# Quantising the gate and up weights one slot later in an eight-core transformer block

### What does this kernel compute?

```python
def fp4_quant_dequant(x):          # blocks of 16 along the last dimension
    scale = jnp.maximum(jnp.max(jnp.abs(xb), axis=-1, keepdims=True) / 6.0, 1e-12)
    idx = jnp.searchsorted(_MID, jnp.abs(xb / scale))
    return (_GRID[idx] * jnp.sign(xb) * scale).reshape(shape)
def fp4_linear(x, w):
    return jnp.einsum('bsk,nk->bsn', fp4_quant_dequant(x), fp4_quant_dequant(w))
...
x = L0_attn_x                                        # (4, 2048, 256)
sa, ca, ga, sb, cb, gb = ...                         # from silu(c) @ wmod
h = _layernorm(x) * (1 + ca) + sa
x = x + ga * linear_attention(h)                     # causal, 16 heads of 16
h = _layernorm(x) * (1 + cb) + sb
gate, y = fp4_linear(h, w_gate), fp4_linear(h, w_up) # 704 x 256 each
return x + gb * fp4_linear(silu(gate) * y, w_down)
```

### What was edited?

The four steps of units 0 to 5 move one slot later (unit k: scales from slot k-1 to k, division from k to k+1, rounding from k+1 to k+2, multiplying back from k+2 to k+3). The steps of units 6 to 9 stay. The transposing jobs of gate and up move from slots 4 to 9 to slots 5 to 10; those of down stay.

```diff
-SCALE_IN, DIVIDE_IN, ROUND_IN, FINISH_IN = ({k + lag: [k] for k in range(FC)} for lag in range(-1, 3))
+SCALE_IN, DIVIDE_IN, ROUND_IN, FINISH_IN = ({k + lag: [k] for k in range(FC)} for lag in range(0, 4))
 for table, slots in ((SCALE_IN, (5, 6, 8, 9)), (DIVIDE_IN, (6, 7, 9, 10)), (ROUND_IN, (8, 9, 10, 11)), (FINISH_IN, (9, 10, 11, 12))):
     for k, slot in zip(range(FC, UNITS), slots):
         table[slot] = table.get(slot, []) + [k]
 ABS_IN = dict(ROUND_IN)
 
 
-WEIGHT_JOBS_IN = {4: [("gu", 0, 0, 0)], 5: [("gu", 0, 1, 0), ("gu", 0, 0, 1)], 6: [("gu", 0, 1, 1)], 7: [("gu", 1, 0, 0)],
-                  8: [("gu", 1, 1, 0)], 9: [("gu", 1, 0, 1), ("gu", 1, 1, 1)], 11: [("wd", 0)], 13: [("wd", 1)], 14: [("wd", 2)]}
+WEIGHT_JOBS_IN = {5: [("gu", 0, 0, 0)], 6: [("gu", 0, 1, 0), ("gu", 0, 0, 1)], 7: [("gu", 0, 1, 1)], 8: [("gu", 1, 0, 0)],
+                  9: [("gu", 1, 1, 0)], 10: [("gu", 1, 0, 1), ("gu", 1, 1, 1)], 11: [("wd", 0)], 13: [("wd", 1)], 14: [("wd", 2)]}
```

### What does the profiler show before the change?

The page is one execution under the profiler, slowest core; times in us unless marked ns, Lnnn a source line. Parts: engine busy times, 40 slices in busy tenths (PEclk is TensorE's granted clock), DMA queues, the critical chain, the costliest instruction groups (busy, mean ns, idle before and its releaser), DMA issues.

```text
span 184.5 us, 3428 instructions; the slowest of 8 cores (182.1 to 184.5 us)
## 1 busy us (share of the span) xinstructions
PE 166.5 (90%) x1173; PEld 127.5 (69%) x1173; DVE 139.2 (75%) x351; ACT 101.2 (55%) x208; POOL 110.3 (60%) x161
## 2 busy tenths in 40 slices
PE   7889979579999999999999979957999999999684
PEld 7783635334677854678777768845988888889563
DVE  1917899793496892585968998599999998786940
ACT  3225979969748967482957545352443533343310
POOL 5502466399048998024592998789788775344430
PEclk9999999999999999999999999996999999999889
DMA  5899991000000000000000000000000000100000
GB/s 130 202 293 264 326 298 44 2 0 0 0 2 4 0 4 0 0 4 2 0 5 0 4 0 0 0 4 0 2 28 5 28 28 0 32 0 28 28 28 28
DMA packets 6692, 8.41 MB, mean 46 GB/s; under 512 B 530, under 2 KB 5522, under 8 KB 6676
## 3 DMA queue, kind: packets, MB, share of 16 engines
q1 hardware_dynamic: 6528, 8.19, 14.8%
q10 hardware_dynamic: 148, 0.01, 0.1%
HBM read 7.16 MB, written 1.05 MB: 44 GB/s over the span
## 4 chain that ended last, share of the span: by engine, by line
PE 55%; DVE 25%; issue 6%; DMA 4%; POOL 4%; ACT 3%; SPq 0%; POOLq 0%; DVEq 0%
PE banks L1054 8%; PE banks L888 8%; PE banks L1072 6%; DMA wmod_sb<-wmod 4%; PE banks L915 4%; PE banks L897 4%; PE banks L979 4%; PE banks L935 3%; PE banks L967 3%; DVE f_hmax L1376 2%; DVE f_h L1369 2%; PE banks L850 2%; PE banks L948 2%; PE banks L944 2%; DVE f_hs L1352 2%
## 5 line engine op out<-in xcount | busy, mean ns | idle before, releaser
L1054 PE MATMUL banks<-guH,f_xqTH 128*128 128x512 f32 (+1 forms) x48 | 19.3, 402 | 0.0
L1054 PE MATMUL banks<-guL,f_xqTH 128*128 128x512 f32 (+1 forms) x48 | 18.5, 386 | 0.0
L1054 PE MATMUL banks<-guH,f_xqTL 128*128 128x512 f32 (+1 forms) x48 | 18.4, 382 | 0.0
L1072 PE MATMUL banks<-wdH,hqTH 128*128 128x256 f32 (+1 forms) x48 | 15.7, 326 | 2.4 <-DVE hqTL L1322 2.4
L850 PE MATMUL banks<-wqkv,hT 128*128 128x512 f32 x32 | 15.6, 609 | 0.8 <-ACT hT L613 0.7
L888 PE MATMUL banks<-hT,wqkv 128*128 128x512 f32 x32 | 14.9, 602 | 1.3 <-ACT cb_row L566 0.9
L474 POOL TENSOR_TENSOR f_ha<-f_ha,f_hnsc 128x704 f32<-128x704 f32 (+2 forms) x10 | 11.4, 1148 | 7.3 <-DVE f_ha L1359 7.0
L487 POOL TENSOR_TENSOR f_hv<-f_h,f_hr 128x704 f32<-128x704 f32 (+2 forms) x10 | 11.5, 1153 | 6.1 <-DVE f_hr L1382 6.1
L1239 DVE SCALAR_TENSOR_TENSOR phiT<-banks,bqk,ex 128x512 f32<-128x512 f32 x8 | 6.0, 751 | 11.8 <-ACT ex L648 11.8
L445 POOL TENSOR_SCALAR_AFFINE_SELECT sT<-sT 128x1024 f32<-128x1024 f32 x8 | 8.7, 1092 | 9.2 <-ACT sT L685 9.2
L1072 PE MATMUL banks<-wdL,hqTH 128*128 128x256 f32 (+1 forms) x48 | 14.2, 295 | 0.0
(11 more groups left out here) (180 smaller groups left out, 508.2 us busy)
## 6 DMA issues: line engine op xcount, KB each, us to landing
X<-x_own SPq DMA_DIRECT2D x2, 512.0 KB, 13.1
wmod_sb<-wmod SPq DMA_DIRECT2D x1, 1024.0 KB, 12.8
out<-X SPq DMA_DIRECT2D x8, 128.0 KB, 1.8
raw_d<-w_down SPq DMA_DIRECT2D x1, 704.0 KB, 10.3
raw_gu<-w_gate SPq DMA_DIRECT2D x1, 640.0 KB, 10.7
raw_gu<-w_up SPq DMA_DIRECT2D x1, 640.0 KB, 10.8
phiT<-x_first SPq DMA_DIRECT2D x2, 256.0 KB, 3.1
wmod_sb<-wmod SPq DMA_DIRECT2D x1, 512.0 KB, 8.0
```

Of the source, the lines that this page charges most:

```text
L1054: last = nc.tensor.matmul(banks[:, 3 * p + piece, 0:w], x[:, p, kc, :], g[:, kc, lo:lo + w], start=(n == 0), stop=(n == len(products) - 1))
L1072: last = nc.tensor.matmul(y_ps, a[0:rows, p, f, :], w[0:rows, f, :], start=(n == 0), stop=(n == len(products) - 1))
```

### What were the times without the change?

| | us |
|---|---|
| median of 3 runs | 187.32 (187.03 to 187.59) |
| the profiled execution, its own time | 186.21 |
| its span, slowest of 8 cores | 184.5 (182.1 to 184.5) |
| TensorE busy | 166.5 (90%) |
| VectorE busy | 139.2 (75%) |
| GpSimd busy | 110.3 (60%) |
| ScalarE busy | 101.2 (55%) |
| mean granted TensorE clock, by core | 0.98 to 0.991 |

### What was predicted before the run?

VectorE was taken to bound the kernel to about 41 us, then almost only TensorE. 2.6 - 0.7 - 0.3 = 1.6 us, plus a third of a microsecond for ScalarE's shorter queue: 187.3 - 1.9 = 185.4 us, range 183.9 to 187.6.

### What happened to the run time?

The kernel now needs 4.5% more time.

| | before | changed |
|---|---|---|
| time, us | 187.18 (median of 4; 185.71 to 187.59) | 194.77 and 195.37 (two more: 204.95 and 206.42) |
| ratio, 95% interval | | 1.045 (1.039 to 1.051), slower |
| the profiled execution, its own time | 186.21 | 194.77 |
| its span, slowest of 8 cores | 184.5 | 193.0 |
| span of a core, median | 183.8 | 190.2 |

What follows compares the result with a forecast made beforehand.

Steps and rivals of the forecast that it cites:

- The start of the query and key products 2.6 us earlier: Ahead of the query and key products: VectorE does one scale step and one rounding less, so they start near 38.4, not 41.06 us.
- From 41 us to the end the chain is almost only TensorE: From the query and key products at 41.06 us to the end, TensorE was taken to make up almost the whole chain.
- The last rounding of gate and up "should fit": Slot 7 on VectorE: the moved rounding was to fit where VectorE was idle 1.46 us ahead of the first mask.
- 0.3 us for GpSimd: Slot 8 on GpSimd: a loss of 0.3 us, as its last gate and up unit falls beside the first causal masks.
- 0.7 us for six transposes on TensorE: TensorE after 41 us: two transposing jobs, six transposes, added where it has no gap; at most 1.0 us, taken as 0.7.
- The strongest way to a slower time, 188.2 us: Slots 8 to 10: deferred work delays GpSimd's masks and ScalarE's score copies, the gain is lost, added transposes remain; slower 0.15.

### Why was the prediction wrong?

It said 185.4 us, with a range up to 187.6; the kernel takes 195 us, 4.5% more than before. The main cause: the shift made new waits of TensorE in slots 6, 9 and 10 (0.95, 2.14 and 1.91 us on core 0, and 0.86 us for the scores of slot 9) and left one of 1.83 us in slot 5 (where the kernel before waited 1.68 us and then 0.50 us, without a fall of the clock), and behind such a wait the granted clock often fell from 1.00 to 0.50, with 1.7 us lost each time. Each core had two to four such falls between 30 and 110 us, and the kernel before had none there. With matmuls that compute nothing put into the gaps, the clock stayed at 1.00 and the kernel took 188.2 us (one execution). With the waits of slots 6, 9 and 10 taken away by placement alone, and the quantising still one slot later, a core took 182.1 us, against 189.8 us changed and 183.1 us before (median spans of cores whose mean granted clock was over 0.9).

- **The start of the query and key products 2.6 us earlier, by one scale step and one rounding less on VectorE.** This held, and was undersized: the median over the cores went from 41.0 to 37.7 us, 3.3 us. On the two cores without a fall of the clock in front of the products they started at 35.5 and 36.1 us, on the six with one at 37.7 to 39.6 us, so that the first fall took part of the lead at once. On the slowest core VectorE also waited 1.9 us for the load of its input, until 19.9 us, so that what it saved ahead of that was lost.
- **From 41 us to the end the chain is almost only TensorE.** This reading holds only up to about 103 us; behind that many steps of VectorE stand in the chain too, and the page before gives VectorE 25% of the whole. The miss does not come from it: all new waits lie ahead of 90 us.
- **The last rounding of gate and up "should fit" into 1.46 us in which VectorE was idle, in slot 7.** This step failed. A gap in one engine's timeline says that the engine is free, not that its operand is there. ScalarE makes the operand behind the key copies of slot 7 and was ready only when the gap was over; the rounding then pushed the first mask, and TensorE waited 0.86 us with the scores of slot 9.
- **0.3 us for GpSimd.** This term was far too small. It looked at the work that moved (one unit's last step into slot 8) and not at what waits for it: GpSimd's division of unit 7 could no longer start before that rounding, stood idle 4.8 us, and the causal mask behind it came 2.1 us too late for TensorE. With that division moved behind the mask, nothing else changed, a core took 185.4 to 185.6 us and not 189.8. The Trainium skill, page "PSUM — Partial Sum Buffer", section "Engine vs sequencer instructions", states that the queues of ScalarE, VectorE and GpSimd are strictly first in, first out; the trace agrees, with the mask at 64.75 us behind a division that it doesn't use and that had stood 4.8 us for its own input.
- **0.7 us for six transposes on TensorE.** Their own time was about right (some 0.8 us). What failed is that the banks were left out: the jobs take their turn in a rotation, and one slot later two of them fell on the bank that the last key product of their slot had just filled, for 0.95 and 1.91 us of waits. The jobs moved alone, with the units in their old slots, made the kernel 190.7 to 191.5 us and showed those two waits on all cores.
- **The strongest way to a slower time, 188.2 us.** Its own terms give 187.3 + 0.7 = 188.0 us. It named delayed masks, which came, but it took a wait of TensorE for its own length. On core 0 the three waits with a fall behind them cost about double: 5.0 us of waits, and then 5.1 us of half clock. With the clock held up the changed kernel took 188.2 us; that this is the same figure is chance. The 7 us above it, at nothing in the prediction, are the largest term that it lacked. The Trainium skill, page "TensorE: Matmul & The Clock Gate", Part 1, states that the clock has two states, 1.2 and 2.4 GHz, set by how busy TensorE has been; the trace agrees for these stretches, with 0.50 in the middle of each and 1.00 on either side, and the same four matmuls at 3.68 and at 1.99 us.

### What carries over to other kernels?

Before a step is moved to another slot, list who waits for it, in the queues of all engines, and which buffer of two it frees: the mask here was held up by a division that shares nothing with it but the queue. Where buffers or banks are handed out in turn, any job added, dropped or moved changes the buffers of all later ones; print the assignment before and after, and look for a job that gets what its neighbour has just filled. On a TensorE that is at full clock and nearly always busy, count a new wait of one or two microseconds up to double, and look at the granted clock of the stretch behind it, on every core; the kernel before had a wait of 1.68 us without a fall, so this is a risk to be priced and no fixed cost.

### What did the runs show of the hardware?

The waits in front of the falls of the clock were short: 0.95 us in slot 6 (between groups of transposes, ahead of 3.68 us where 1.99 us is usual), 2.14 us in slot 9 and 1.91 us in slot 10. Not every core fell behind every wait: in the changed kernel core 0 had falls at 46, 62 and 82 us and none at 34 us, core 1 at 34 and 82 us only, though both had all four waits. The three cores with four falls had the longest spans, 191.2 to 193.0 us, and the others 188.1 to 190.2 us. Over the executions the same kernel gave spans from 188.0 to 193.6 us, where those of the kernel before lay mostly between 181 and 185 us (cores with a mean granted clock over 0.9). A program's time is that of the slowest of its eight cores, so it follows the core that fell most often: filling the gaps brought a median core 4.4 us and the kernel, by one execution, 6.6 to 7.2 us. Dummy matmuls of the identity, 4 to 9 of them in a gap, were enough to hold the clock at 1.00 there.
